# Two attention layers on one core: another order for the first loads, products and VectorE pieces

## The edit

- Wk is issued ahead of x; the query bias bq goes into two spare columns beside the transposed weights.
- The first product is M, then the query constant f by itself (its own bank), then x: first one tile (xT 0), then the three others of the half (xT 2), the first query tile, the second half of x, and u.
- The rest of the first half's query, (q 0 2), goes behind the first tile's scores, with (q 0 1) behind it. The orders of the three terms in the first two tiles change.
- The row sum of the first half is taken in two pieces (tile 0, then tiles 1 to 3). VectorE reads (q 0 1) at the end of its tile 2 and sums the second half's row products at the end of its tile 3 (before: both around tile 1).
- The warm-up matmuls are 5 ahead of wT, 1 ahead of M and 1 ahead of x, in place of 7 at the start.
- The output transposes of the group before last go to a bank of their own (scores1).

```diff
-    WARM_UP = 7
+    WARM_UP = {("wT", 0, 0): 5, ("M", 0, 0): 1, ("xT", 0, 0): 1}
...
-    for i, use in enumerate([("wT", 0, 0), ("xT", 0, 0), ("M", 0, 0), ("xT", 0, 1), ("u", 0, 0), ("q", 0, 0),
-                              ("q", 0, 2)]):
+    for i, use in enumerate([("wT", 0, 0), ("M", 0, 0), ("f", 0, 0), ("xT", 0, 0), ("xT", 0, 2), ("q", 0, 0),
+                              ("xT", 0, 1), ("u", 0, 0)]):
         put(-1, i, *use)
+    put(0, 0, "q", 0, 2)
...
-        put(at, 0, "q", s, 1)
+        put(at, int(first), "q", s, 1)
...
-    bank_of |= {("xT", 0, 0): "pT0", ("xT", 0, 1): "pT1", ("M", 0, 0): "y", ("u", 0, 0): "scores1", ("q", 0, 1): "pT0",
-                ("q", 0, 2): "y"}
+    bank_of |= {("o", len(groups) - 2, 0): "scores1", ("xT", 0, 0): "scores0", ("xT", 0, 2): "pT0", ("xT", 0, 1): "pT1", ("M", 0, 0): "y", ("f", 0, 0): "scores1",
+                ("u", 0, 0): "scores1", ("q", 0, 1): "y"}
...
-                    if b == 0 and c == 0:
-                        sp.dma_start(w_in[0][:, 1, :], wk).then_inc(k_in, 16)
-
+
+            sp.dma_start(w_in[0][:, 1, :], wk).then_inc(k_in, 16)
             load_image(0)
...
+                if c == 0:
+                    row_products(0, 0, 0, 1)
+                row_products(0, c, c == 0)
...
-            for use in (("wT", 0, 0), ("M", 0, 0), ("xT", 0, 0), ("xT", 0, 1), ("q", 0, 0), ("q", 0, 2)):
+            for use in (("wT", 0, 0), ("M", 0, 0), ("f", 0, 0), ("xT", 0, 0), ("xT", 0, 2), ("q", 0, 0), ("xT", 0, 1)):
                 read_aux(use, first_uses[use])
-            sum_products(0, 0)
+            sum_products(0, 0, 0, 1)
...
-                if n == 1:
+                if n == 0:
+                    sum_products(0, 0, 1)
+                if n == 2:
+                    read_aux(("q", 0, 1), aux_number["q", 0, 1])
+                if n == 3:
                     sum_products(0, 1)
...
+                elif kind == "f":
+                    pe.wait_ge(q_bias_in, 16)
+                    last = nc.tensor.matmul(row[:, 0:1], wqkT[0][:, 1, :P], wqkT[0][:, 0, P:P + 1], start=True, stop=True)
                 elif kind == "u":
                     pe.wait_ge(bk_rows_ready, 1)
-                    nc.tensor.matmul(tiles[:, 0, :], bk_rows[:], wqkT[0][:, 0, :], start=True, stop=True)
-                    nc.tensor.matmul(tiles[:, 1, 0:1], bk_rows[:], b_in[0][:, WQ[0]:WQ[0] + 1], start=True, stop=True)
-                    last = nc.tensor.matmul(tiles[:, 1, 1:2], wqkT[0][:, 1, :], b_in[0][:, WQ[0]:WQ[0] + 1],
-                                            start=True, stop=True)
+                    last = nc.tensor.matmul(row[:, :P + 1], bk_rows[:], wqkT[0][:, 0, :P + 1], start=True, stop=True)
...
                     if n == 1:
                         pe.wait_ge(*freed(("u", 0, 0)))
-                        pe.wait_ge(fb_ready, 1)
-                        pe.wait_ge(*freed(("q", 0, 2)))
+                        pe.wait_ge(aux_hi, hi_number["q", 0, 2] + 1)
```

More of the change, by code:

```diff
@@ L166, in two_layers_of_attention, with part_cols @@
     bank_of = dict.fromkeys(aux_number, "aux")
-    bank_of |= {("xT", 0, 0): "pT0", ("xT", 0, 1): "pT1", ("M", 0, 0): "y", ("u", 0, 0): "scores1", ("q", 0, 1): "pT0",
-                ("q", 0, 2): "y"}
+    bank_of |= {("o", len(groups) - 2, 0): "scores1", ("xT", 0, 0): "scores0", ("xT", 0, 2): "pT0", ("xT", 0, 1): "pT1", ("M", 0, 0): "y", ("f", 0, 0): "scores1",
+                ("u", 0, 0): "scores1", ("q", 0, 1): "y"}
     in_bank = {name: [aux_at[k] for k in aux_order if bank_of[aux_at[k]] == name] for name in bank_of.values()}
-    def q_cols(s, c):
+    def part_cols(s, c):
         if s == 0 and c != 1:
@@ L195, in two_layers_of_attention @@
         wvT = sb("wvT", [P, P])
-        wqkT = [sb(f"wqkT{l}", [P, 2, P]) for l in range(LAYERS)]
+        wqkT = [sb(f"wqkT{l}", [P, 2, P + 2]) for l in range(LAYERS)]
         foldT = sb("foldT", [P, P])
@@ L260, in two_layers_of_attention @@
                  "y": y[:].rearrange("p (a b) -> p a b", b=P),
+                 "scores0": scores[0][:, COLS:].rearrange("p (a b) -> p a b", b=P),
                  "scores1": scores[1][:, :COLS].rearrange("p (a b) -> p a b", b=P)}
@@ L283, in two_layers_of_attention @@
         qk_bias_in = sem("qk_bias_in")
+        q_bias_in = sem("q_bias_in")
         vp_in = sem("vp_in")
@@ L343, in keys_ready @@
                 return [(x_lo_ready, (s - 1) * CHUNKS + c + 1)]
-            return [(aux_hi, hi_number["xT", 0, c] + 1), freed(("xT", 0, c))]
+            part = c if c else 2
+            return [(aux_hi, hi_number["xT", 0, part] + 1), freed(("xT", 0, part))]
         def row_terms(n):
             s, i = n // TILES, n % TILES
-            return s * CHUNKS + i // PER + 1 if s < B else B * CHUNKS + (s - B) * V_PARTS + i // 3 + 1
+            if n == 0:
+                return 1
+            return 1 + (s * CHUNKS + i // PER + 1 if s < B else B * CHUNKS + (s - B) * V_PARTS + i // 3 + 1)
         def span(g):
@@ L378, in load_image @@
                     if b >= 2:
-                        sp.wait_ge(*freed(("xT", b - 2, c)))
+                        sp.wait_ge(*freed(("xT", b - 2, 2 if b == 2 and c == 0 else c)))
                         sp.wait_ge(v_lo_ready, (b - 2) * CHUNKS + c + 1)
-                        sp.wait_ge(dots_ready, (b - 2) * CHUNKS + c + 1)
+                        sp.wait_ge(dots_ready, (b - 2) * CHUNKS + c + 2)
                     sp.dma_start(x_in[b % 2][:, rows, :], x_tok[b, :, rows, :]).then_inc(x_ready[b][c], 16)
-                    if b == 0 and c == 0:
-                        sp.dma_start(w_in[0][:, 1, :], wk).then_inc(k_in, 16)
+            sp.dma_start(w_in[0][:, 1, :], wk).then_inc(k_in, 16)
             load_image(0)
@@ L422, in _, with row_products @@
             POOL_STEPS = 4 * NEWTON_STEPS + 2
-            def row_products(s, c):
+            def row_products(s, c, a=0, b=PER):
                 if s:
-                    pool.wait_ge(c_ready, (s - 1) * CHUNKS + c + 1)
+                    pool.wait_ge(c_ready, (s - 1) * CHUNKS + c + 2)
                 pool.wait_ge(x_ready[s][c], 16)
-                nc.gpsimd.tensor_tensor(dots[c][:, :, :P], x_in[s % 2][:, PER * c:PER * (c + 1), :],
-                                        u0[:, None, :P].broadcast_to([P, PER, P]), ALU.mult).then_inc(dots_ready, 1)
+                nc.gpsimd.tensor_tensor(dots[c][:, a:b, :P], x_in[s % 2][:, PER * c + a:PER * c + b, :],
+                                        u0[:, None, :P].broadcast_to([P, b - a, P]), ALU.mult).then_inc(dots_ready, 1)
             pool.wait_ge(ident_ready, 1)
-            pool.wait_ge(qk_bias_in, 16 * 2)
+            pool.wait_ge(qk_bias_in, 16)
             nc.gpsimd.tensor_scalar(bk_rows[:], ident[:], 0.0, b_in[0][:, WK[0]:WK[0] + 1], ALU.mult, ALU.add
@@ L438, in _ @@
                 nc.gpsimd.tensor_copy(dots[c][:, :, P], u0[:, P:P + 1].broadcast_to([P, PER])).then_inc(const_ready, 1)
-                row_products(0, c)
+                if c == 0:
+                    row_products(0, 0, 0, 1)
+                row_products(0, c, c == 0)
             nc.gpsimd.memset(ones[:], 1.0).then_inc(ones_ready, 1)
@@ L453, in _ @@
                 cols = slice(c * COLS, (c + 1) * COLS)
-                pool.wait_ge(*freed(("xT", 0, c)))
+                pool.wait_ge(*keys_ready(0, c)[1])
                 nc.gpsimd.tensor_tensor(r[0][:, cols], r_hi[0][:, cols].bitcast(F32), r_lo[0][:, cols].bitcast(F32),
@@ L539, in _ @@
             act.dma_start(w_in[0][:, 0, :], wq).then_inc(q_in, 16)
-            for i, b in enumerate((bq, bk)):
-                act.dma_start(b_in[0][:, i:i + 1], column(b)).then_inc(qk_bias_in, 16)
+            act.dma_start(wqkT[0][:, 0, P:P + 1], column(bq)).then_inc(q_bias_in, 16)
+            act.dma_start(b_in[0][:, 1:2], column(bk)).then_inc(qk_bias_in, 16)
             nc.scalar.preload_act_table(ACT.Exp)
@@ L549, in evacuate @@
                 tiles, row = bank(use)
-                if kind in ("mean", "var", "bias", "bias2", "z", "M") or use == ("wT", 0, 0):
+                if kind in ("mean", "var", "bias", "bias2", "z", "M", "f") or use == ("wT", 0, 0):
                     return
                 if kind == "q":
-                    cols = q_cols(s, c)
+                    cols = part_cols(s, c)
                     row = row[:, :cols.stop - cols.start]
@@ L557, in evacuate @@
                     if s == 0:
+                        cols = part_cols(s, c)
+                        row = row[:, :cols.stop - cols.start]
                         nc.scalar.activation(r_hi[b][:, cols], row, ACT.Copy).then_inc(aux_hi, 1)
@@ L576, in evacuate @@
                 elif kind == "wT":
-                    nc.scalar.activation(wqkT[s][:], tiles[:, 0:2, :], ACT.Copy).then_inc(freed(use)[0], 1)
+                    nc.scalar.activation(wqkT[s][:, :, :P], tiles[:, 0:2, :], ACT.Copy).then_inc(freed(use)[0], 1)
                 elif kind == "u":
```

(63 more changed lines are left out.)

## The computation

```python
# layer 0, x: (4, 1024, 128)
q = x @ wq + bq;  k = x @ wk + bk;  v = x @ wv + bv
attn = softmax(q @ k.T * 128 ** -0.5)
x = (attn @ v) @ wp + bp + x
# layer 1
h = group_norm(x, 32 groups) * gamma + beta
q, v, k = split(h @ w_qkv + b_qkv)
attn = softmax(scale * q @ k.T)
x = (attn @ v) @ w_out + b_out + x
```

## The kernel as it stood

| | before |
|---|---|
| time, median of 3 | 283.85 us (283.75 to 284.44) |
| the profiled execution: time, span | 284.58 us, 282.8 us |
| TensorE matmul (PE) busy | 278.5 us, 98% |
| TensorE weight load (PEld) busy | 237.9 us, 84% |
| VectorE (DVE) busy | 229.4 us, 81% |
| ScalarE (ACT) busy | 178.1 us, 63% |
| GpSimd (POOL) busy | 82.8 us, 29% |
| granted TensorE clock | 1.00 |

### Profiler output for the unedited kernel

One profiled execution on the slowest core, in us unless ns is written; L12 is line 12 of the kernel. 1 busy time (PEld: TensorE's weight loads), 2 busy tenths in 40 slices (PEclk: granted clock), 3 DMA queues, 4 the chain that ended last, 5 costly groups with the idle time before them and its releaser, 6 DMA issues.

```text
span 282.8 us, 4532 instructions
## 1 busy us (share of the span) xinstructions
PE 278.5 (98%) x1585; PEld 237.9 (84%) x1585; DVE 229.4 (81%) x425; ACT 178.1 (63%) x331; POOL 82.8 (29%) x127
## 2 busy tenths in 40 slices
PE   8999999999999999999999999999999999999995
PEld 7888888888888888887888888888888888888894
DVE  1899878798788998988887898869688687869962
ACT  2698666756766765675666847466576657566641
POOL 1888406705365056701102015410100101010000
PEclk9999999999999999999999999999999999999999
DMA  6211231110010100101010010120201121012312
GB/s 169 54 39 26 52 36 41 37 39 0 1 37 3 37 4 9 29 2 37 0 39 0 0 38 3 36 41 12 64 2 37 37 37 41 0 37 40 53 33 65
DMA packets 12613, 8.97 MB, mean 32 GB/s; under 512 B 2672, under 2 KB 11632, under 8 KB 12592
## 3 DMA queue, kind: packets, MB, share of 16 engines
q0 software_dynamic: 1680, 3.96, 6.8%
q1 hardware_dynamic: 10480, 4.66, 6.5%
q10 hardware_dynamic: 432, 0.07, 0.1%
HBM read 6.56 MB, written 2.13 MB: 31 GB/s over the span
## 4 chain that ended last, share of the span: by engine, by line
PE 98%; ACT 0%; issue 0%; DVE 0%
PE scores L967 32%; PE y L1010 30%; PE pT L985 20%; PE aux L930 4%; PE aux L914 3%; PE aux L909 2%; PE aux L846 1%; PE scores L935 1%; PE scores L1010 1%; PE aux L840 1%; PE pT L840 1%; PE aux L896 0%; PE aux L902 0%; PE aux L891 0%; PE aux L875 0%; ACT o_tok L566 0%
## 5 line engine op out<-in xcount | busy, mean ns | idle before, releaser
L792 DVE TENSOR_SCALAR_CACHE_REDUCE nscores<-scores,c_all 128x1024 f32<-128x1024 f32 x64 | 82.0, 1281 | 23.6 <-PE scores L967 22.6
L620 ACT ACTIVATE pT_hi<-pT 128x512 fp32r<-128x512 f32 x128 | 69.3, 595 | 26.2 <-PE pT L985 25.3
L806 DVE TENSOR_TENSOR pT_lo<-pT,pT_hi 128x512 fp32r<-128x512 f32 x128 | 82.0, 682 | 2.9 <-ACT pT_hi L620 2.7
L626 ACT ACTIVATE probs<-nscores,neg_max 128x1024 f32<-128x1024 f32 x64 | 74.0, 1156 | 1.6 <-DVE nscores L792 1.4
L985 PE MATMUL pT<-ident,probs 128*128 128x128 f32 x512 | 66.8, 273 | 0.0
L985 PEld LDWEIGHTS pT<-ident,probs 128*128 128x128 f32 x512 | 59.0, 142 | 5.2 <-issue 0.6
L1010 PE MATMUL y<-pT_hi,v_hi 128*128 128x512 f32 (+1 forms) x128 | 54.6, 427 | 0.0
L967 PE MATMUL scores<-r_hi,q_hi 128*128 128x512 f32 x128 | 51.8, 405 | 0.0
L967 PE MATMUL scores<-r_lo,q_hi 128*128 128x512 f32 x128 | 50.7, 396 | 0.0
L967 PE MATMUL scores<-r_hi,q_lo 128*128 128x512 f32 x128 | 50.3, 394 | 0.0
L1010 PE MATMUL y<-pT_lo,v_hi 128*128 128x512 f32 (+1 forms) x128 | 49.5, 387 | 0.0
(11 more groups left out here) (166 smaller groups left out, 295.6 us busy)
## 6 DMA issues: line engine op xcount, KB each, us to landing
inv_all<-inv_rows POOLq DMA_DIRECT2D x15, 256.0 KB, 4.5
x_in<-in_x_dram SPq DMA_DIRECT2D x8, 256.0 KB, 3.8
out_dram<-o_tok SPq DMA_DIRECT2D x7, 256.0 KB, 2.4
out_dram<-o_tok SPq DMA_DIRECT2D x2, 128.0 KB, 1.8
inv_rows<-inv_sum POOLq DMA_DIRECT2D x15, 2.0 KB, 8.8
w_in<-in_L_conv_w_qkv_dram SPq DMA_DIRECT2D x1, 192.0 KB, 3.3
w_in<-in_L_conv_wq_dram ACTq DMA_DIRECT2D x1, 64.0 KB, 3.0
w_in<-in_L_conv_wk_dram SPq DMA_DIRECT2D x1, 64.0 KB, 3.1
```

Of the source, the lines that this page charges most:

```text
L620: nc.scalar.activation(pT_hi[g % 2][:, PER * half:PER * (half + 1), P * q:P * (q + 1)], pT[half][:], ACT.Copy).then_inc(pT_hi_ready[half], 1)
L626: nc.scalar.activation(probs[n % PBUFS][:], nscores[n % 2][:], ACT.Exp, scale=-1.0, bias=neg_max[:, n:n + 1], accum_out=row_sum[:, n:n + 1 ...
L792: nc.vector.tensor_scalar(nscores[n % 2][:], scores[n % 2][:], c_all[:, n:n + 1], None, ALU.subtract, ALU.min, accum_out=neg_max[:, n:n + ...
L806: nc.vector.tensor_tensor(pT_lo[g % 2][:, rows, cols], pT[half][:], pT_hi[g % 2][:, rows, cols].bitcast(F32), ALU.subtract).then_inc(pT_lo ...
```

## Forecast, written ahead of the run

Prediction: TensorE bounds the kernel behind its first scores, except a stretch where VectorE sets the pace and the last transposes; 283.85 + 0.7 - 0.1, rounded down a little to 284.4 us, between 283.4 and 285.1.

## Timing with the edit

The kernel now needs 0.64% more time.

| | before | after |
|---|---|---|
| time, median of 8 | 283.94 us (283.75 to 284.44) | 285.64 us (285.14 to 287.18) |
| ratio to before, 95% interval | | 1.0064 (1.0046 to 1.0083) |
| the profiled execution: time, span | 284.58 us, 282.8 us | 287.18 us, 285.4 us |

The change makes the kernel slower. The eight times lie in two groups: five from 285.14 to 285.65 us and three from 286.90 to 287.18 us, while those of before lie within 0.7 us. The profiled execution is the longest of the second group, so its trace must not be taken for the median; a trace of an execution near the first group's times stands with the experiments.

What follows compares the result with a forecast made beforehand.

Steps and rivals of the forecast that it cites:

- the start: Ahead of the third tile: first scores 0.7 us earlier, the third tile's scores only 0.3 to 0.5 us earlier.
- The chain on VectorE: Third minimum to third remainders: two pieces add about 1.2 us, start 0.4 to 0.5 us earlier; 0.7 us later.
- The base: Time before the change, from which the sum starts: 283.85 us.
- The end: Last transposes, behind an eviction from the same bank: the other bank saves about 0.1 us.

Runs made afterwards that it cites:

- 285.10 us execution: The changed kernel run once more as it is, for a second trace: 285.10 us.

## Review

### Why the prediction was wrong

I forecast 284.4 us, likeliest within 0.3% of before; it took 285.64 us, 0.64% slower and above my range. The direction was right, and so was the delay on VectorE. The step that failed is the start: I credited it with 0.4 to 0.5 us in every execution.

**Main cause.** VectorE's two pieces that were put off: the remainder of the second half's query (0.74 us) and the row sum of that half (0.68 us). In the new order the scores of the second and third tile come later than VectorE could take them, so it is idle 0.57 and 0.55 us ahead of those two minima; the change puts the two pieces behind them, where VectorE works almost without a gap and TensorE waits for its remainders. When only these two pieces were moved into the idle time, the kernel took 284.02 us, the same as before (284.15 us on that chip); TensorE's wait of 0.99 us went, and with the first scores starting at the same time (7.13 against 7.12 us) the transposes behind that wait came 1.36 us earlier.

**Step by step.**

- The chain on VectorE. I forecast that the change adds about 1.2 us to it behind the third minimum and takes 0.4 to 0.5 us off its start. In the trace of a 285.10 us execution the minimum starts 0.66 us earlier (13.78 against 14.44 us), the chain to the third pair of remainders is 1.36 us longer (7.86 us from one start to the other, against 6.50 us), and TensorE's transposes start 0.70 us later. I called VectorE packed there; before, it does wait 0.19 us once. Against the one trace of before that step was right, and so was the net of 0.7 us.
- The start. I expected scores some 0.7 us earlier and the third tile's 0.3 to 0.5 us earlier, and took TensorE's rate (1.2 or 2.4 GHz) for a given. This is the step that failed. With early full rate the first scores start 1.53 us earlier (7.12 against 8.65 us) and the third tile's 0.51 us; but in three of eight executions the changed kernel takes about 1.7 us more, and the trace of one of them has TensorE at 1.2 GHz up to 10.1 us and the third tile's scores 1.51 us later than before. This I had not forecast. What the new start gives without the two pieces is seen with these in the idle time: eight of twelve executions are 0.32 us quicker than before in the median, four are 1.2 to 1.8 us slower, and the median of all twelve gains 0.13 us, not 0.4 to 0.5 us. Another run shows what a late full rate can cost: the kernel before, with 2 warm-up matmuls in place of 7 and no work delayed by it, kept 1.2 GHz up to 12.5 us and took 286.99 us, 2.7 us more.
- The base. I read the differences off a trace of an execution of 284.58 us and added them to a median of 283.85 us. Against the traced execution the quicker one of the changed kernel is 0.52 us longer, near the 0.6 us that I had summed (0.7 less 0.1 us); against the median its quicker group is 1.4 us up (285.32 against 283.94 us). By my estimate up to 0.6 us of the missing size, which is 284.58 less 283.94 us, lies there; it overlaps with the start's smaller credit, and the two are not to be added. Why that execution of before was longer than its median was not traced. Its TensorE was still at 1.2 GHz in the product M (its two records in 0.46 us, from 5.82 us, as in the kernel with 2 warm-ups) and at the upper level by 7.1 us; whether other executions of before have it sooner is open. So are differences of 0.3 us between the series, as the median of before itself went from 283.94 to 284.33 us from one to another.
- The end. I took 0.1 us off for the last transposes. With the transposes ahead of them in another bank, they wait for VectorE's sum instead of ScalarE's copy: they start 0.83 us behind the transposes before them (279.47 to 280.30 us), against 0.85 us before. That saved nearly nothing.

Timeline of the end in the 285.10 us execution, where the last sum, its transposes and its copy follow each other:

```profile
279.47 0.38 PE L867 MATMUL scores<-ident,r 128*128 128x128 f32 x2
279.67 0.48 DVE L768 SCALAR_TENSOR_TENSOR r<-scores,vb,r 128x256 f32<-128x256 f32 x1 [2.32 <-PE scores L1039]
...
280.30 0.41 PE L867 MATMUL aux<-ident,r 128*128 128x128 f32 x2 [0.45 <-DVE r L768]
```

The median of eight falls on the slowest of the quicker executions, and the quicker group by itself is 1.38 us above before (285.32 against 283.94 us): so most of the 1.70 us goes with the main cause, and the three long executions add some 0.3 us by moving the median up within that group. In the one of the three that was traced, the late full rate lengthens the start. Long executions remained in four of twelve with the pieces in the idle time, and in two of twelve when these also had the warm-ups of before; none of these was traced, so that a late rate is behind them too is not shown. None of the 45 timings of the kernel before lies more than 0.5 us above its median. Which part of the new start brings the long ones about is not settled.

### What to carry to other kernels

An engine that does not bound the kernel over its whole span can bound a stretch: there, a piece of its work is free only in its own idle time, and "later" is not the same as "off the path". After work ahead of it moves, look again for the idle time, as the old place need not be idle either: with the two pieces back at their old places in the new order, the kernel still took 285.13 us. And read a median against a trace only when the traced execution's own time is near it; if times fall into two groups, trace one of each.

### What the runs showed of the hardware

TensorE's upper level can come at quite different times with the same instructions. In one execution of the changed kernel two warm-up products behind M take 0.30 us (5.02 to 5.32 us), in another 0.56 us (5.43 to 5.99 us), and there 512 columns still take 0.42 us at 9.7 us. TensorE's timeline in the quicker one, then in the longer one:

```profile
5.02 0.47 PE L959 MATMUL scores<-warm 128*128 128x128 f32 x2
5.32 0.27 PE L859 MATMUL scores<-ident,x_in 128*128 128x128 f32 x1
```

```profile
5.43 0.77 PE L959 MATMUL scores<-warm 128*128 128x128 f32 x2
5.99 0.42 PE L859 MATMUL scores<-ident,x_in 128*128 128x128 f32 x1
```

Ahead of that, TensorE had in both begun at 1.1 us with ten records of warm-up matmuls (two to each float32 matmul), and its weight loads stood still for only 0.39 us ahead of M, for the copy of the transposed weights. The Trainium skill, page "TensorE: Matmul & The Clock Gate", section "What's actually happening", has it that 1.2 GHz is the default from which activity releases the array, and that the number of slow matmuls varies between executions of one kernel. These traces agree: full rate by 5 us in the one, from 10.1 us in the other.

The clock column of the profile did not show it. Busy time by stretch in the longer execution (columns: stretch, busy of PE, PEld, DVE, ACT and POOL, granted clock, DMA share, GB/s):

```profile
0.00:10.00 10.00, 8.80 (x36) 8.11 (x37) 3.13 (x9) 3.19 (x6) 1.56 (x9) 1.00 0.61 158
```

It reads 1.00 over the stretch in which the spacing of the rows is that of 1.2 GHz. The Trainium skill, page "TensorE: Matmul & The Clock Gate", section "Seeing it yourself", warns that the records of the clock gate have been unreliable on trn2; here the spacing of equal matmuls, 0.42 against 0.23 us, was the reading to trust.
